# Maxima of quads 5 and 4 of W_fc behind the scans, first folds between halves of W_out blocks 6 and 7

## The edit

Halves of quads 0 to 3 are still reduced between the scans, at the same places. Those of quad 5, which stood behind scans 36 and 38, come behind the first norm ln(0). Those of quad 4, which stood there, come behind ln(1), followed as before by quads 6 and 7. On TensorE the two 512-column halves of W_out blocks 6 and 7 are parted, and folds 2 to 7 are put between and around them. No instruction is added or removed.

```diff
--- before.py
+++ after.py
@@ -256,7 +256,7 @@
             return rre[AGAIN[i][0]][:]
 
 
-        HALVES = [13, 16, 19, 21, 24, 26, 31, 33, 36, 38]
+        HALVES = [13, 16, 19, 21, 24, 26, 31, 33]
 
         XS = [0, 1, 0, 1, 4, 5, 0, 1] + [2, 3] * 4
         xs_no = lambda b: XS[b]
@@ -684,7 +684,7 @@
                                           start=(k == 0), stop=(k == NCH - 1))
                         mm.then_inc(f_full, 1)
 
-                def w_out(b):
+                def w_out(b, halves=(0, 1)):
 
                     if b % 4 == 0:
                         t.wait_ge(s_yc, 8 * (b // 4) + 8)
@@ -697,7 +697,7 @@
                         t.wait_ge(l_add, b - 1)
                     if b == EORD[0]:
                         t.wait_ge(f_free, WG)
-                    for h in range(2):
+                    for h in halves:
                         if b in EORD[1:]:
 
                             t.wait_ge(e_free, 2 * EORD.index(b) + h - 1)
@@ -831,13 +831,17 @@
                 w_out(15)
                 fold_fc(0)
                 fold_fc(1)
-                w_out(6)
+                w_out(6, (0,))
                 fold_fc(2)
                 fold_fc(3)
+                w_out(6, (1,))
                 trans(3)
-                w_out(7)
-                for n in range(4, 8):
-                    fold_fc(n)
+                fold_fc(4)
+                fold_fc(5)
+                w_out(7, (0,))
+                fold_fc(6)
+                fold_fc(7)
+                w_out(7, (1,))
                 trans(4)
                 trans(5)
 
@@ -1234,12 +1238,12 @@
                     scan(n)
                     if n in HALVES:
                         i = HALVES.index(n)
-                        amax_q([0, 1, 2, 3, 5][i // 2], i % 2)
+                        amax_q(i // 2, i % 2)
                 ln(0)
-                amax_q(4, 0)
-                amax_q(4, 1)
+                amax_q(5, 0)
+                amax_q(5, 1)
                 ln(1)
-                for q in (6, 7):
+                for q in (4, 6, 7):
                     amax_q(q, 0)
                     amax_q(q, 1)
                 amax_all(0)
```

## The program it belongs to

```python
h = x @ W_in.T + b_in                       # 1024 -> 1024
s_t = s_(t-1) * decay + B_p * h_t;  y = C_p * s_t      # scan over the sequence, per channel
x = layernorm(x + layernorm(y @ W_out.T + b_out) * gamma + beta)
# fake_quant: scale = max|W| / 127; Wq = clip(round(W / scale), -128, 127) * scale
h = gelu(x @ fake_quant(W_fc).T + b_fc + 2 * (x @ A_fc.T) @ B_fc.T)          # 1024 -> 4096
h = h @ fake_quant(W_proj).T + b_proj + 2 * (h @ A_proj.T) @ B_proj.T        # 4096 -> 1024
x = layernorm(x + h)
```

## Baseline

| what | us |
|---|---|
| median of 3 runs (lowest to highest) | 675.43 (674.23 to 677.51) |
| profiled execution, its own time | 674.83 |
| profiled execution, span of the slowest core (of all: 668.7 to 673.3) | 673.3 |
| TensorE (PE) matmuls busy | 619.3 (92%) |
| VectorE (DVE) busy | 342.2 (51%) |
| ScalarE (ACT) busy | 283.9 (42%) |
| GpSimd (POOL) busy | 184.2 (27%) |

### Profiler output for the unedited kernel

How to read it: one execution, slowest core, us unless ns; L and a number is a source line. 1 busy time by engine, 2 the same in 40 slices (tenths; PEclk the granted TensorE clock), 3 DMA queues, 4 the chain that set the end, 5 groups by cost and what they waited for, 6 DMA issues and landing times.

```text
span 673.3 us, 8814 instructions; the slowest of 8 cores (668.7 to 673.3 us)
## 1 busy us (share of the span) xinstructions
PE 619.3 (92%) x2857; PEld 280.5 (42%) x2914; DVE 342.2 (51%) x365; ACT 283.9 (42%) x353; POOL 184.2 (27%) x225
## 2 busy tenths in 40 slices
PE   1899896889887998999999999999999999999995
PEld 0344342434333443444444444444444444444442
DVE  0649976986699997787663212243412222000232
ACT  1356652457798848932066610026650004441000
POOL 5314332444221000223342373234410233000130
PEclk9989997989899999999999999999999999999998
DMA  8999999766666889776634301224200211000111
GB/s 112 173 254 298 223 270 336 273 228 199 210 249 196 335 253 279 256 168 210 210 127 134 117 32 62 94 94 157 94 32 32 89 68 63 1 0 1 63 62 63
DMA packets 20498, 102.99 MB, mean 153 GB/s; under 512 B 2659, under 2 KB 2787, under 8 KB 17510
## 3 DMA queue, kind: packets, MB, share of 16 engines
q1 hardware_dynamic: 18582, 91.94, 40.2%
q0 software_dynamic: 1872, 10.49, 9.6%
HBM read 91.93 MB, written 20.97 MB: 168 GB/s over the span
## 4 chain that ended last, share of the span: by engine, by line
PE 74%; DVE 8%; issue 6%; DMA 4%; ACT 3%; POOL 2%; another core or an unknown queue 1%; DVEq 0%; POOLq 0%; ACTq 0%
PE pO L793 31%; PE pF L772 29%; PE pF L683 4%; DMA xr<-xTt 4%; PE pF L750 2%; PE pF L707 2%; DVE samax L1088 2%; PE pF L793 2%; DVE srb L1081 2%; ACT ub L910 2%; DVE wfc L1140 1%; PE pO L707 1%; PE pO L741 1%; PE pF L721 1%
## 5 line engine op out<-in xcount | busy, mean ns | idle before, releaser
L772 PE MATMUL pF<-ybuf,wfc 128*128 128x512 bf16 x1002 | 226.1, 380 | 1.2
L793 PE MATMUL pO<-wpj,G 128*128 128x512 bf16 x942 | 217.4, 379 | 2.1 <-DVE lnr L1205 1.2
L975 ACT ACTIVATE G<-pF,sv,sscal 128x512 bf16<-128x512 f32 x128 | 99.2, 775 | 200.4 <-PE pF L772 197.3
L772 PEld LDWEIGHTS pF<-ybuf,wfc 128*128 128x128 bf16 x1024 | 100.2, 98 | 120.3 <-issue 1.7
L793 PEld LDWEIGHTS pO<-wpj,G 128*128 128x128 bf16 x960 | 93.8, 98 | 113.8 <-issue 1.6
L1205 DVE SCALAR_TENSOR_TENSOR lnr<-pO,sscal,lnr 128x1024 f32<-128x1024 f32 x13 | 16.7, 1283 | 180.1 <-PE pO L793 171.0
L683 PE MATMUL pF<-xr,win 128*128 128x512 bf16 x314 | 74.4, 396 | 20.1 <-DMA xr<-xTt 16.8
L683 PEld LDWEIGHTS pF<-xr,win 128*128 128x128 bf16 x320 | 31.6, 101 | 62.3 <-issue 29.4
L599 POOL TENSOR_SCALAR lnr<-lnr,rs,nb 128x1024 f32<-128x1024 f32 x14 | 16.7, 1192 | 103.5 <-DMA lnr<-aspill 64.7
L1081 DVE TENSOR_TENSOR_SCAN srb<-decay,carry,ub 128x512 f32<-128x512 f32 x32 | 40.0, 1275 | 7.8 <-ACT ub L910 4.9
L910 ACT ACTIVATE ub<-pF,cbb,cb 128x512 bf16<-128x512 f32 x40 | 30.8, 769 | 30.7 <-PE pF L683 30.7
(11 more groups left out here) (104 smaller groups left out, 522.5 us busy)
## 6 DMA issues: line engine op xcount, KB each, us to landing
rawp<-wpjP SPq DMA_DIRECT2D x9, 2048.0 KB, 10.9
rawq<-wfcQ SPq DMA_DIRECT2D x8, 2048.0 KB, 30.5
rre<-wpjP SPq DMA_DIRECT2D x16, 512.0 KB, 17.2
lnr<-xtok SPq DMA_DIRECT2D x14, 512.0 KB, 4.6
aspill<-lnr SPq DMA_DIRECT2D x14, 512.0 KB, 3.6
lnr<-aspill SPq DMA_DIRECT2D x14, 512.0 KB, 3.3
yout<-lnr SPq DMA_DIRECT2D x13, 512.0 KB, 2.6
xr<-xTt POOLq DMA_DIRECT2D x5, 1024.0 KB, 18.8
```

Source lines behind the costliest of these rows:

```text
L772: mm = t.matmul(fb(n), qdst(q)[:, k, 128 * m:128 * m + 128], ybuf[tt][:, k, :], start=(k == 0), stop=(k == NCH - 1))
L793: return t.matmul(pR(b)[:, 512 * h:512 * h + 512], G[:, gslot(m), 128 * (b % 4):128 * (b % 4) + 128], pdst(m)[:, 512 * h:512 * h + 512], s ...
L975: s.activation(G[:, p, :], fb(n), AF.Gelu, bias=col(C_BFC, m), scale=sscal[:, 1:2]).then_inc(f_free, 1)
```

## Timing with the edit

The kernel needs nearly the same time, 0.49% more.

The changed kernel takes 679.62 us (median of 11 runs, 677.22 to 696.59), the kernel before 675.58 us beside it (11 runs). The ratio is 1.0049, 95% interval 1.0030 to 1.0067: slower by half a per cent, some 3.3 us. The profiled execution took 678.75 us, and its cores 669.1 to 677.2 us (before: 668.7 to 673.3). Four of the cores (0, 2, 5 and 7) are slower than any was before; the other four took 669.1 to 671.7 us.

A forecast was written before the change was run, and what follows sets the result against it. The prediction took TensorE to be held by the store of block 8, landing behind quads 6 and 7. It summed 675.4 - 0.3 (transpose) - 0.9 (parted blocks) = 674.2 us, range 669.0 to 677.5.

The forecast's parts named there:

- That little of the earlier maximum would arrive: Last W_fc maximum on VectorE some 8 us earlier, but TensorE reaches its transpose only behind early blocks 11, 12 and block 3.
- That the store of block 8 lands when quads 6 and 7 have landed, however early it is issued: Sync queue: issued ten microseconds earlier behind quads 6 and 7, the store still lands near 124.5 us.
- A gain of 0.3 us at the transpose: TensorE's transpose of the W_fc maximum: block 11 starts 2.3 us earlier, slow clock gives some 2 us back; 0.3 us gained.
- 124.5 us in the sum: Expected landing time of the first of two stores, block 8's, behind quads 6 and 7 in the sync queue.
- the 2 us set for them: TensorE at block 11: eight matmuls on a fallen clock, 3.62 us against 1.89 warm, give some 2 us back.
- the median of two stores (11.5 us): Time two such stores took in the median, given beside the block 8 landing near 124.5 us.
- Parting blocks 6 and 7 saves 1.3 us: TensorE, W_out blocks 6 and 7: waits for VectorE's folds are hidden, so the second transposition behind them ends 1.3 us earlier.
- I count 0.9 us net: Net gain of parting blocks 6 and 7: 1.3 us earlier, less the later block 7 and first W_proj load.
- 0.4 us was set aside for it: Allowance, within the 0.9 us net, for block 7 ending later and the first W_proj load starting later.
- The prediction's own counter-case: Block 8's store lands later and the later W_proj load stalls its first maximum: 679.0 us; slower by over 0.5%, chance 0.12.
- the term at the transpose: The 0.3 us gain expected at TensorE's transpose of the W_fc maximum.

## Review

### Why the prediction was wrong

It said 674.2 us and no measurable change; it was 679.6 us and slower by 0.49% (0.30 to 0.67%). The main cause of the loss is a wait that the change opened on VectorE: the first half maximum of W_proj waits 3.3 to 4.1 us for its 2 MB load on four of eight cores, and behind it TensorE of the slowest core idles 4.4 us and then runs eight matmuls in 3.62 us instead of 1.89. With that load parted into two of 1 MB, and nothing else altered, the ratio to the kernel before fell from 1.0049 to 0.9984 (0.9958 to 1.0009); the same parting in the kernel before did nothing (0.9999). With the maxima left where they were and only the folds put between the block halves the ratio was 1.0040 (1.0019 to 1.0061), and with the load parted as well 0.9989 (0.9974 to 1.0004).

**That little of the earlier maximum would arrive: right.** The prediction followed the maximum to its transpose on TensorE, behind blocks whose evictions wait for a store. The maximum was ready 5.9 us earlier on the mean of the cores (131.3 against 137.2 us), and none of that reached TensorE: it idles 7.6 to 10.5 us at block 11.

**That the store of block 8 lands when quads 6 and 7 have landed, however early it is issued: right.** On core 7, the slowest, it was issued 11 us earlier and landed at 128.1 against 128.0 us. The page DMA: Bandwidth & Descriptors of the Trainium skill, section Issuing engines are not separate DMA queues, says that transfers from all issuing engines interleave on the same 16 DMA engines, and that issuing from several saves only issue time. The run with the stores of blocks 8 and 9 on ScalarE's queue agrees in part only: the store of block 8 still took 12.7 us, but that is far less than the 24.4 us behind the quads, and the eviction that waited came 10.2 us earlier.

**A gain of 0.3 us at the transpose: wrong in size and sign.** The transpose came at 141.5 us on the mean of the cores against 139.7 us before. Over three profiles with the maxima moved (the change, the moved maxima alone, the change with the load parted) the mean is 141.3 us, over four without the move 140.2 us, so the move costs about 1.1 us here. The mis-sized term was the landing of the store of block 8: 124.5 us in the sum, 124.2 to 128.2 us measured over the cores, 126.5 us on the mean. Block 11 then started at 127.3 us on the mean and not at 125.3; the slow matmuls behind the wait cost 2.1 us, close to the 2 us set for them. Beside the 124.5 us the prediction gave the median of two stores (11.5 us) on one core; there the first of the two took 13.6 us and landed at 125.4 us. The move alone measured 1.0020 (0.9999 to 1.0041), which leaves open whether the whole kernel loses by it.

**Parting blocks 6 and 7 saves 1.3 us: right for the stretch.** From the first fold to the first matmul with W_fc it took 18.0 us before and 16.5 us after, on the mean of the cores.

**"I count 0.9 us net" for the later load of W_proj: this is the step that failed.** The load was seen to start later, and 0.4 us was set aside for it. The margin was never worked out. In the kernel before VectorE asks for this load 10.9 us after its issue on core 7, and it took 10.1 us: 0.8 us to spare, the least of the eight cores. Parting the blocks moves both ends at once. The last half of block 7, which must be done before the load may start, comes behind four more folds (4 to 7): counted from the first fold the load is issued after 12.8 us instead of 10.9. And the maximum behind the folds is asked for after 20.4 us instead of 21.8. The request now comes 7.6 us after the issue on seven of eight cores, while the load takes 8.0 to 11.6 us. About 1.5 us of the 4.1 us on core 7 are that the load itself took longer (11.6 against 10.1 us); why it did, no run shows. The prediction's own counter-case named this wait (with 679.0 us), but in one breath with a later store, as the exception; it is the rule on half of the cores, and the slowest core makes the time. Without that wait (the load parted) the kernel stands at 0.9984 of the time before, where the forecast of 674.2 us is 0.9982. That closeness is partly luck, as the term at the transpose had the wrong sign.

**Which cores wait.** In the changed kernel's profile the waiting cores are one of each pair 0/1, 2/3, 4/5, 6/7: the one whose load was issued later (each time counted from its own core's start), landing in 10.7 to 11.6 us against 8.0 to 8.4. The page HBM Reference of the Trainium skill, section Specifications (TRN2), says that the two cores of a memory domain share its bandwidth. The trace is in keeping with that, since before, too, the core that issued later in each pair had the slower load (9.6 to 10.1 against 7.4 to 8.1 us). It is so in all four pairs of all eight profiles of this case, and which core of a pair is the later one changes from profile to profile. But no run here shifted one core against its neighbour on purpose, so the sharing is argued and not shown.

### What to carry to other kernels

When work is put between two halves of a step, ask what waits for the second half: a load that may start only then starts later, while its reader has come closer. Work out the margin, request minus issue against the load's time on the slowest core, for each load around the change, not only for those that wait now. And an engine freed early helps only as far as the next link of its chain lets it; here a wait cured at one store reappeared at the next one behind it.

### What the runs showed that was not expected

- The same 2 MB load took 7.4 us on one core and 10.1 us on its neighbour in one execution of the kernel before, and 8.0 and 11.6 us in one of the changed kernel. With the load parted in the changed kernel its first 1 MB took 4.9 to 7.5 us; on the slow core of each pair (6.6 to 7.5 us) that is more than half of the whole load's 10.7 to 11.6 us.
- Relieving one store gained nothing: with the stores of blocks 8 and 9 on ScalarE's own queue the maximum was transposed 9.1 us earlier on core 7, and the kernel took 1.0081 (1.0045 to 1.0117) of the time before instead of 1.0049 (1.0030 to 1.0067).
- The long idle of TensorE at block 11 costs little more afterwards than the short one of the kernel before: the next eight matmuls took 3.62 us behind 10.46 us of idleness and also 3.62 us behind 5.27 us, about half the pace of warm ones (1.89 us), and the eight after them 2.49 against 2.05 us. The granted clock of the stretches from 121 us on was 0.50, which is 1.2 GHz:

TensorE's busy time and clock in the changed kernel, core 7 (stretch, its length, busy time of PE, PEld, DVE, ACT and POOL, granted clock, DMA share, GB/s):

```profile
117.00:121.00 4.00, 1.51 (x8) 0.49 (x5) 4.00 (x4) 0.00 (x0) 0.00 (x0) 0.97 0.93 320
121.00:125.00 4.00, 0.00 (x0) 0.00 (x0) 4.00 (x3) 0.00 (x0) 0.00 (x0) 0.50 0.94 377
125.00:129.00 4.00, 0.02 (x1) 0.05 (x2) 4.00 (x2) 0.77 (x2) 0.00 (x0) 0.50 0.95 390
129.00:133.00 4.00, 4.00 (x10) 1.40 (x11) 3.89 (x5) 0.32 (x1) 0.00 (x0) 0.50 0.19 74
```
